# One list of steps behind the last cross attention of a Perceiver layer, and token loads issued by ScalarE

### What is the reference?

```python
# x (16, 64, 256), ctx (16, 128, 256), itok (16, 64); all float32
x = x + xattn(layernorm(x), ctx, itok, ...)   # 16 heads of 128, latent keys of 64 columns, band mask
x = x + attn(layernorm(x), ...)               # 16 heads of 16, causal
x = x + ffn(layernorm(x), ...)

def ffn(x, router_w, router_bias, wg, wu, wd, swg, swu, swd):   # E, F, K = 64, 64, 4; S, HS = 2, 256
    flat = x.reshape(n, d)
    logits = flat @ router_w
    scores = softmax(logits)
    _, topk_idx = top_k(logits + router_bias, K)
    topk_scores = take_along_axis(scores, topk_idx)
    topk_scores = topk_scores / topk_scores.sum(-1, keepdims=True)
    comb = zeros((n, E)).at[arange(n)[:, None], topk_idx].set(topk_scores)
    g = silu(einsum('nd,edf->nef', flat, wg))
    u = einsum('nd,edf->nef', flat, wu)
    routed = einsum('ne,nef,efd->nd', comb, g * u, wd)
    sg = silu(einsum('nd,sdh->nsh', flat, swg))
    su = einsum('nd,sdh->nsh', flat, swu)
    shared = einsum('nsh,shd->nd', sg * su, swd)
    return routed + shared
```

### What was edited?

The two lists behind the last cross attention become one, `TAIL_ORDER`, whose entries name their tile, and in which the steps of tiles 5, 6 and 7 and the shared part's pieces stand in a new order. Token loads for groups 4 to 15 are issued by ScalarE, on its own DMA queue, right behind the copy that follows the turning of the tokens four groups earlier; the sync engine's loop issues only expert loads. TensorE's value product of the self attention now waits for the copy of the turned rows by name.

```diff
--- before.py
+++ after.py
@@ -81,19 +81,19 @@
          ("s", 0), ("x", 9.5), ("a", 3), ("s", 1), ("x", 10), ("c", 2), ("x", 11), ("b", 4), ("s", 2), ("a", 4),
          ("x", 12.5), ("b", 5), ("s", 3), ("a", 4.5), ("b", 6), ("a", 4.6), ("x", 12), ("x", 14), ("b", 6.5),
          ("x", 13), ("x", 15), ("a", 4.7), ("b", 7), ("a", 5), ("x", 16), ("b", 7.5), ("b", 9), ("x", 17), ("a", 6)]
-LAST_ORDER = [("y", 18), ("a", 0), ("c", 1), ("b", 1), ("b", 2), ("a", 0.5), ("a", 1), ("b", 3), ("a", 2), ("a", 3), ("c", 2), ("g", 0),
-              ("g", 1), ("u", 0), ("b", 4), ("b", 5), ("b", 6), ("a", 4), ("a", 4.5), ("g", 2), ("a", 4.6), ("u", 1),
-              ("f", 0), ("h", 0), ("f", 1), ("a", 4.7), ("a", 5), ("b", 6.5), ("h", 1), ("b", 7), ("b", 7.5),
-              ("d", 0), ("r", 0), ("a", 6), ("b", 9), ("f", 2)]
-END_ORDER = [("c", 1), ("b", 1), ("g", 3), ("b", 2), ("f", 3), ("u", 2), ("b", 3), ("c", 2), ("g", 4), ("b", 4), ("d", 1), ("b", 5),
-             ("h", 2), ("f", 4), ("r", 1), ("b", 6), ("u", 3), ("b", 6.5), ("b", 7), ("g", 5), ("h", 3), ("b", 7.5),
-             ("d", 2), ("f", 5), ("b", 9), ("r", 2), ("u", 4), ("h", 4), ("u", 5), ("h", 5), ("d", 3), ("d", 4),
-             ("r", 3), ("r", 4), ("w", 0), ("d", 5), ("r", 5), ("ids", 0), ("eid", 0), ("w", 1)]
+TAIL_ORDER = [("y", 18, 7), ("b", 1, 6), ("a", 0, 7), ("u", 0), ("a", 0.5, 7), ("c", 1, 5), ("b", 2, 6), ("a", 1, 7),
+              ("a", 2, 7), ("g", 0), ("f", 0), ("h", 0), ("b", 3, 6), ("g", 1), ("a", 3, 7), ("a", 4.5, 7),
+              ("a", 4.6, 7), ("a", 4, 7), ("b", 4, 6), ("u", 1), ("b", 5, 6), ("b", 6, 6), ("a", 4.7, 7),
+              ("b", 6.5, 6), ("u", 2), ("f", 1), ("a", 5, 7), ("b", 7, 6), ("g", 2), ("f", 2), ("b", 7.5, 6),
+              ("h", 1), ("c", 2, 5), ("h", 2), ("a", 6, 7), ("d", 0), ("b", 1, 7), ("b", 9, 6), ("b", 2, 7),
+              ("b", 3, 7), ("u", 3), ("g", 3), ("r", 0), ("c", 1, 6), ("b", 4, 7), ("g", 4), ("b", 5, 7), ("f", 3),
+              ("d", 1), ("h", 3), ("b", 6, 7), ("b", 6.5, 7), ("g", 5), ("b", 7, 7), ("c", 2, 6), ("d", 2), ("u", 4),
+              ("f", 4), ("f", 5), ("r", 1), ("b", 7.5, 7), ("r", 2), ("u", 5), ("b", 9, 7), ("d", 3), ("h", 4),
+              ("h", 5), ("d", 4), ("r", 3), ("w", 0), ("r", 4), ("d", 5), ("ids", 0), ("eid", 0), ("r", 5), ("w", 1)]
 E_PRE = 6
 
 PE_TILES = (6, 7, 5)
 RES_ORDER = (0, 6, 1, 7, 2, 3, 5, 4)
-TAIL_STEPS = ("g", "u", "f", "h", "d", "r", "ids", "eid", "w")
 PICKS = 12
 WAVES = 12
 
@@ -327,11 +327,8 @@
 
         def interleave(steps, t_x, t_a, t_b, t_c):
             tiles = {"x": t_x, "y": t_a, "a": t_a, "b": t_b, "c": t_c}
-            for kind, what in (ORDER if t_x is not None else LAST_ORDER if t_a is not None else END_ORDER):
-                if kind in TAIL_STEPS:
-                    if kind in steps:
-                        steps[kind](what)
-                elif kind == "s":
+            for kind, what in ORDER:
+                if kind == "s":
                     if t_a is None and kind in steps and t_x == 0:
                         steps[kind](what)
                 elif tiles[kind] is not None and (kind, what) in steps:
@@ -343,8 +340,11 @@
             interleave(steps, 2, 1, 0, None)
             with eng.Fori(3, NT) as t:
                 interleave(steps, t, t - 1, t - 2, t - 3)
-            interleave(steps, None, NT - 1, NT - 2, NT - 3)
-            interleave(steps, None, None, NT - 1, NT - 2)
+            for kind, what, *tile in TAIL_ORDER:
+                if tile and (kind, what) in steps:
+                    steps[(kind, what)](*tile)
+                if not tile and kind in steps:
+                    steps[kind](what)
 
         def is_last(t):
             return isinstance(t, int) and t == NT - 1
@@ -388,6 +388,14 @@
 
             n = RES_ORDER.index(t)
             return sum(1 if a in PE_TILES else TOPK for a in RES_ORDER[:n + 1]) - 1
+
+
+        def load_tokens(eng, g):
+            k = g % QBUF
+            if g >= QBUF:
+                done(eng, "q_xT_pe", g - QBUF)
+            eng.dma_start(x_blk[k].rearrange("p (j d) -> p j d", j=QB),
+                          xs.rearrange("(g j p) d -> g p j d", j=QB, p=P)[g]).then_inc(ld_tok[k], 16)
 
 
         @block.sync
@@ -435,13 +443,6 @@
             with sp.Fori(3, NT) as t:
                 load_ctx(t)
 
-            def load_tokens(g):
-                k = g % QBUF
-                if g >= QBUF:
-                    done(sp, "q_xT_pe", g - QBUF)
-                sp.dma_start(x_blk[k].rearrange("p (j d) -> p j d", j=QB),
-                             xs.rearrange("(g j p) d -> g p j d", j=QB, p=P)[g]).then_inc(ld_tok[k], 16)
-
             def load_own(g):
                 k = g % WBUF
                 if g >= WBUF:
@@ -474,13 +475,11 @@
             load_own(5)
             sp.wait_ge(scattered, 16 * TOPK * NT)
             for g in range(QBUF):
-                load_tokens(g)
+                load_tokens(sp, g)
             sp.wait_ge(row_set, 16 * TOPK * NT)
             sp.dma_start(row_of[:, :], row_units).then_inc(ld_r, 16)
             sp.wait_ge(eid_ready, 1)
             for g in range(NQ):
-                if g + QBUF < NQ:
-                    load_tokens(g + QBUF)
                 if g + WBUF < NQ:
                     load_own(g + WBUF) if g + WBUF < NQ_OWN else load_more(g + WBUF)
 
@@ -1180,6 +1179,8 @@
                 done(act, "q_xT_pe", g)
                 done(act, "q_up_pe", g - 1)
                 s.copy(xT_q.rearrange("p (a n) -> p a n", a=2), ps[:, 0:2, :]).then_inc(S["q_xT"], 1)
+                if g + QBUF < NQ:
+                    load_tokens(act, g + QBUF)
 
             def quad(g):
                 done(act, "q_up_pe", g)
@@ -1382,6 +1383,7 @@
                 last.then_inc(S["a_qk_pe"], 1)
 
             def a_v(t):
+                done(pe, "a_nT", t)
                 done(pe, "a_on", t - 1)
                 for c in range(DC):
                     last = m.matmul(bank(7)[:, 0:D], anT[:, c, :], w_qkvT[:, c, 2 * D:3 * D],
```

### Where does the old version spend its time?

The page is one execution under the profiler, slowest core; times in us unless marked ns, Lnnn a source line. Parts: engine busy times, 40 slices in busy tenths (PEclk is TensorE's granted clock), DMA queues, the critical chain, the costliest instruction groups (busy, mean ns, idle before and its releaser), DMA issues.

```text
span 468.5 us, 11221 instructions
## 1 busy us (share of the span) xinstructions
PE 410.8 (88%) x4287; PEld 348.4 (74%) x4287; DVE 286.5 (61%) x804; ACT 152.4 (33%) x291; POOL 185.3 (40%) x245
## 2 busy tenths in 40 slices
PE   4989989999999999999999988879589767789773
PEld 3857879798798898897987977757378656568552
DVE  1284564698697697787886961747576543345227
ACT  2124343443362453535434515311033222222000
POOL 5911020202623604605506337052604765657720
PEclk9999999999999999999999999899969999999799
DMA  8934970001101002017001755062535999960057
GB/s 262 349 73 188 395 297 24 2 1 33 40 0 57 11 1 67 0 61 275 0 0 45 226 176 183 0 226 88 159 114 178 379 374 376 377 232 26 2 184 264
DMA packets 45394, 67.27 MB, mean 144 GB/s; under 512 B 7993, under 2 KB 39881, under 8 KB 44336
## 3 DMA queue, kind: packets, MB, share of 16 engines
q1 hardware_dynamic: 38848, 57.88, 36.0%
q0 software_dynamic: 5632, 8.43, 5.2%
q10 hardware_dynamic: 880, 0.50, 0.4%
HBM read 48.63 MB, written 22.07 MB: 151 GB/s over the span
## 4 chain that ended last, share of the span: by engine, by line
PE 54%; issue 11%; SPq 9%; POOL 9%; DMA 8%; DVE 5%; ACT 3%; ACTq 1%; POOLq 0%; DVEq 0%
PE ps L1203 10%; SPq L461 6%; PE ps L1347 6%; PE ps L1325 5%; PE ps L1364 5%; PE ps L1425 3%; POOL token_results L649 3%; PE ps L1299 3%; PE ps L1289 3%; PE ps L1480 3%; PE ps L1403 2%; PE ps L1470 2%; PE ps L1380 2%; DMA extra<-expert_tokens 2%; DMA is_all<-token_results 2%
## 5 line engine op out<-in xcount | busy, mean ns | idle before, releaser
L588 POOL TENSOR_TENSOR rstd<-rstd,half_neg 128x1 f32<-128x1 f32 x8 | 4.5, 558 | 123.7 <-DVE rstd L696 123.7
L649 POOL DMA_INDIRECT token_results<-is_all,row_u x32 | 31.6, 988 | 32.5 <-DVE is_all L996 24.5
L1470 PE MATMUL ps<-xT,big 128*128 128x256 f32 x128 | 34.3, 430 | 1.7 <-DVE OT L996 1.7
L630 POOL DMA_INDIRECT row_of_slot<-row_now,slot_now x32 | 32.1, 1004 | 8.6 <-issue 8.5
L1470 PEld LDWEIGHTS ps<-xT,big 128*128 128x128 f32 x128 | 27.6, 219 | 6.5 <-issue 1.9
L1325 PE MATMUL ps<-early,queries 64*64 64x128 f32 x1024 | 31.6, 273 | 0.0
L621 POOL DMA_INDIRECT expert_tokens<-rn,slot_now x28 | 28.2, 1007 | 7.9 <-issue 7.9
L1097 ACT ACTIVATE pool_b<-pool_b 128x1024 f32<-128x1024 f32 x16 | 16.9, 1057 | 43.5 <-DVE pool_b L765 43.5
L762 DVE TENSOR_REDUCE x_max<-ps 128x8 f32<-128x1024 f32 x16 | 19.5, 1220 | 18.8 <-PE ps L1325 18.8
L1325 PEld LDWEIGHTS ps<-early,queries 64*64 64x64 f32 x1024 | 27.8, 133 | 3.6 <-issue 3.6
L1347 PEld LDWEIGHTS ps<-kv_nat,xpT 128*128 128x128 f32 x256 | 29.2, 192 | 1.5 <-issue 1.5
(11 more groups left out here) (271 smaller groups left out, 986.8 us busy)
## 6 DMA issues: line engine op xcount, KB each, us to landing
expert_tokens<-big SPq DMA_DIRECT2D x8, 1024.0 KB, 11.0
xpT<-expert_tokens SPq DMA_DIRECT2D x8, 512.0 KB, 8.3
big<-in_experts_dram SPq DMA_DIRECT2D x2, 1536.0 KB
big<-in_experts_dram SPq DMA_DIRECT2D x16, 192.0 KB
early<-in_ctx_dram SPq DMA_DIRECT2D x8, 256.0 KB, 2.8
big<-in_w_o_dram SPq DMA_DIRECT2D x1, 2048.0 KB
extra<-expert_tokens SPq DMA_DIRECT2D x4, 512.0 KB, 7.2
ON<-expert_tokens SPq DMA_DIRECT2D x4, 512.0 KB
```

The costliest lines, as they stand in the source:

```text
L630: g.indirect_dma_start(out=row_table, out_offset=bass.IndirectOffsetOnAxis(ap=slot_now[:, j:j + 1], axis=0), in_=row_now[:, j:j + 1], in_o ...
L649: g.indirect_dma_start(out=y_rows, out_offset=bass.IndirectOffsetOnAxis(ap=row_u[:, u:u + 1], axis=0), in_=y_blk[k][:, j * D:(j + 1) * D], ...
L1470: last = m.matmul(bank(2 * part + k)[:, 2 * P * n:2 * P * n + 2 * P], w[:, k, c, P * n:P * n + P], xT[:, c, 2 * v:2 * v + 2, :], start=(c ...
```

### What were the times without the change?

| what | before |
|---|---|
| median of 3 runs | 467.75 us (465.82 to 472.32) |
| the profiled execution: time, span | 470.23 us, 468.5 us |
| mean granted clock of TensorE | 0.97 |
| TensorE busy | 410.8 us, 88% |
| VectorE busy | 286.5 us, 61% |
| GpSimd busy | 185.3 us, 40% |
| ScalarE busy | 152.4 us, 33% |
| DMA moved, the sync engine's queue (q1) | 67.27 MB, 57.88 MB |

### Did it help?

New time over old: 0.9595, so faster.

| what | before | after |
|---|---|---|
| median (range) | 467.72 us (465.82 to 472.32) | 450.00 us (448.64 to 450.49) |
| ratio, 95% interval | | 0.9595 (0.953 to 0.966) |
| the profiled execution: time, span | 470.23, 468.5 us | 449.9, 448.1 us |
| mean granted clock of TensorE | 0.97 | 0.98 |
| TensorE busy | 410.8 us, 88% | 404.4 us, 90% |

The kernel is 17.7 us faster. The last three rows divide the spans of the two profiled executions: -10.96 us ahead of the first result scatter, -10.62 us between the first and the last, +1.18 us behind the last, -20.4 us in all. The profiled execution of before was 2.5 us longer than its median, that of after was not; hence 20.4 here and 17.7 in the medians.

A forecast was written before the change was run, and what follows sets the result against it. From the first expert result to the last, GpSimd's back-to-back row scatters were taken to set the end. 467.75 us - 10 (queue) - 2 (list) gave about 456 us, range 450.5 to 462.

The forecast's parts named there:

- The direction: The whole kernel gets faster: by over 2% with chance 0.78, within 2% 0.20, slower by over 2% 0.02.
- the first term: Expert groups: token loads issued earlier by ScalarE close nearly all gaps between GpSimd's result scatters, -10 us.
- the second: The reordered step list: removes TensorE's 3.44 us wait for tile 7's normalized rows, -2 us, within -5 to +3.
- The queue: Expert groups: token loads stand behind eight expert loads; issuing them from ScalarE four groups ahead closes gaps, -10 us.
- The new order of steps: The list ahead of the expert groups: tile 7's power goes before tile 6's scatters, -2 us, within -5 to +3.
- Little of this reaches the end: Row table: read only after tile 7's row scatters, which wait for tile 6's, now after tile 7's power; list only -2 us.
- The power's place counts for little: GpSimd: tile 7's power ahead of tile 6's scatters ends TensorE's 3.44 us wait; whole list put at -2 us.
- The wait of 3.35 us ahead of the expert ids stays: TensorE ahead of the expert ids: the 3.35 us remain, still waiting for the last token counts or down products.
- The strongest rival: Expert loads take the token loads' DMA place, groups stay late, list delays row table: about 465 us; within 2%, chance 0.20.

### Why was the prediction wrong: one of its two terms was four to five times too small?

Measured 450.0 us, forecast 456 with a range from 450.5. The direction and the first term were right; the second was mis-sized.

**The main cause of the outcome is two separate gains of about 10 us each.** Starting from the new kernel, the time rose from 450.0 to 460.3 us with the token loads put back on the sync engine's queue, and to 460.8 us with the old step lists put back. Starting from the kernel before, the queue alone brought 7.0 us and the list alone 7.6 us. So the parts sum to 21.1 us counted from the one side and to 14.6 us from the other, around the 17.7 us measured; each of these ratios is known to about 3 us, and whether more than that stands behind the difference was not shown. In the profiled executions the parts are clean: the first result scatter starts 10.96 us earlier, which the list does, and from the first to the last it takes 81.07 instead of 91.69 us, which the queue does.

**The queue, forecast -10 us: right.** The step was that the token loads of the expert groups came late because they were issued late, behind expert loads, and not because DMA lacked bandwidth. In the kernel before, seven of the 16 groups of result scatters on GpSimd had waited 12.5 us in all, 0.3 us of each being ordinary issue. With the loads on ScalarE's queue the one for group 12 was issued at 370.04 instead of 403.09 us (391.52 us with the new list and the old queue), no wait of over 0.31 us was left between the first result scatter and the last, and removing just this part cost 10.3 us. The transfers themselves were no quicker: for groups 4 to 15 it took 9.7 us (median) from issue to landing, against 9.9 us, and from 380 to 400 us DMA moved 380 GB/s against 377. This is what the Trainium skill says in "DMA: Bandwidth & Descriptors", section "Issuing engines are not separate DMA queues": transfers of all issuing engines run on the same 16 DMA engines, and a second issuer saves only time on the sequencer. The trace agrees, with these 380 and 377 GB/s. The page adds that this time "is usually small relative to the DMA itself". Here it was not: each token load stood behind eight issues of expert loads, 4.0 to 5.8 us in the trace before, one turn after another, and the measurement decides.

**The new order of steps, forecast -2 us within -5 to +3: wrong, it is worth 10.8 us (7.6 counted from the kernel before).** Three steps of it failed.

1. *"Little of this reaches the end"*, because tile 7's row scatters wait for tile 6's, and these would now start after tile 7's power. This took as fixed the time at which tile 6's slots (the places that its rows are scattered to) are known. It was not: they came at 301.17 instead of 307.54 us, so that tile 6's scatters began at 303.66 instead of 308.51 us in spite of the power ahead of them, and the row table was read at 333.72 instead of 343.41 us. I had looked for waits that the new list removes and had seen one, TensorE's 3.44 us for tile 7's normalized rows. The larger loss was no wait of TensorE: tile 7's attention scores, whose inputs were there at 285.3 us in the kernel before, stood in the old list behind the turning of tile 6's rows, which came only at 287.8 us, and were computed at 289.68 us. With this place alone put back in the new kernel the time was 455.4 us, 5.4 us more.
2. *The power's place counts for little.* This is GpSimd's power -1/2 of tile 7's router norm, which the new list puts ahead of tile 6's token scatters. With it put back behind them the kernel took 454.9 us, 4.9 us more. The gap of 4.11 us that this opens on TensorE is followed by a granted clock of 0.71 from 310 to 315 us, so its products are slow as well: the three groups behind tile 7's turned rows took 6.15 us instead of 4.39.
3. *The wait of 3.35 us ahead of the expert ids stays.* TensorE's wait fell to 0.71 us, as the new list has the last sum of the shared part behind the ids. This was worth little by itself: TensorE then waited 3.98 us for the first tokens.

With both places put back together the kernel took 460.3 us, the costs adding up to all that the list brings. So both are needed. They are not sufficient: the same two moves made in the old lists, with the new queue, gave 455.7 us, 5.1 of the 10.8 us, with an uncertainty of some 3 us. There the early scores gained nothing, because the turning of their exponentials still stood behind three shared products, two of which waited 1.34 us for a silu and then ran at less than full clock. That the products' places make up the missing half is read from this trace; it was not tried by itself, and which of the places count stays open.

**The clock.** In the profiled execution of before the granted clock was 0.66 from 290 to 300 us, that is part of the time at 1.2 instead of 2.4 GHz; the engine had been idle five times for 0.46 to 0.91 us in the 15 us ahead of it. After, with two gaps of 0.46 and 0.31 us in that stretch, it was 1.00:

```profile
290.00:300.00 10.00, 10.00 (x62) 8.71 (x59) 6.16 (x21) 4.55 (x7) 1.19 (x2) 0.66 0.02 2
```

```profile
290.00:300.00 10.00, 9.54 (x60) 8.36 (x59) 8.49 (x40) 5.30 (x8) 2.08 (x3) 1.00 0.02 2
```

(The third number from the end is the granted clock.) The old lists with the new queue had 0.83 there, with five gaps of nearly the same lengths, and tile 6's slots at 307.0 us, 0.5 us earlier than the kernel before although that execution was 1.2 us later at the end of tile 7's cross attention. So some 1.7 us between two executions with the same order went with the clock, and part of the 6.37 us by which tile 6's slots came earlier may be the clock too. How large that part is in the medians was not shown.

**The strongest rival**, expert loads that take the token loads' place and keep the groups late, did not occur. Issuing eight expert loads did take longer, up to 8.0 us instead of 5.8, but from the first result scatter to the last TensorE waited only about 1.1 us in all for expert weights, and no wait of GpSimd came from it. Nor did the new order delay the row table, which was read 9.7 us earlier.

### What carries over to other kernels?

Where one queue issues two kinds of loads in program order, compare the time at which a load is issued with the time at which its buffer was free; if the difference is large while the time to land is ordinary, let another engine issue at that moment: here this closed the gaps at the same bandwidth. When a static list is reordered, don't size it by the waits that vanish: follow the chain of the last tile's steps through all engines, and ask of each step when its inputs were ready and when it ran, since work that stands ahead of a ready step makes no gap. And test a "cause" both ways: taking two places back cost all of the gain here, but putting the two alone into the old lists brought only about half.

### What did the runs show of the hardware?

Token loads of 512 KB, in both kernels beside the sync engine's expert loads, took as long to land from ScalarE's queue (median 9.7 us) as from the sync engine's (9.9 us); ScalarE spent 0.37 to 0.41 us on each issue. The indirect scatters of 128 rows went out every 1.29 us, whether DMA moved 380 GB/s (380 to 400 us) or 2 (415 to 426 us). A gap of 4.11 us on TensorE was followed by a granted clock of 0.71 from 310 to 315 us, where work of 4.39 us took 6.15, so that the gap cost more than its length.
